# Routed experts without the turn of their activations, with weights loaded for each tile

**Trace summary.** One profiled execution on the slowest core, in us unless ns is written; L12 is line 12 of the kernel. 1 busy time (PEld: TensorE's weight loads), 2 busy tenths in 40 slices (PEclk: granted clock), 3 DMA queues, 4 the chain that ended last, 5 costly groups with the idle time before them and its releaser, 6 DMA issues.

```text
span 1074.9 us, 26031 instructions
## 1 busy us (share of the span) xinstructions
PE 954.3 (89%) x6592; PEld 728.6 (68%) x6593; DVE 733.7 (68%) x2496; ACT 613.1 (57%) x2213; POOL 669.9 (62%) x935
## 2 busy tenths in 40 slices
PE   4988888988888888889769999999999999999987
PEld 2777777777777777777655666666667666776544
DVE  3788888888888988888755344444444444454696
ACT  3667766767677777767532455555555555555211
POOL 1267777777777777777662477677777677777100
PEclk9999999999999999999879899999999999999999
DMA  5511111111111111111315433333333333331794
GB/s 154 200 37 33 36 37 37 33 33 39 36 36 33 39 38 33 39 38 62 110 33 98 99 96 95 95 91 90 94 93 96 93 92 93 93 94 32 273 363 146
DMA packets 91623, 90.43 MB, mean 84 GB/s; under 512 B 21277, under 2 KB 73098, under 8 KB 91204
## 3 DMA queue, kind: packets, MB, share of 16 engines
q1 hardware_dynamic: 71876, 55.07, 18.4%
q0 software_dynamic: 17408, 33.87, 9.6%
q10 hardware_dynamic: 2304, 1.07, 0.6%
HBM read 49.72 MB, written 42.31 MB: 86 GB/s over the span
## 4 chain that ended last, share of the span: by engine, by line
PE 43%; DVE 17%; issue 16%; DMA 12%; POOL 9%; ACT 1%; POOLq 1%; SPq 0%; DVEq 0%; ACTq 0%
DMA x_rows<-payload,slot 11%; PE ps L1071 11%; POOL x_rows L432 9%; PE ps L1082 9%; DVE payload L751 3%; PE ps L1108 3%; PE ps L1066 3%; PE ps L1076 3%; PE ps L1092 3%; PE ps L1098 3%; PE ps L1035 2%; DVE kvbd L677 2%; PE ps L942 2%; DVE w_gu L881 1%; PE ps L1044 1%
## 5 line engine op out<-in xcount | busy, mean ns | idle before, releaser
L443 POOL DMA_INDIRECT y_rows<-y_sb,xin x288 | 283.0, 983 | 141.8 <-issue 80.5
L432 POOL DMA_INDIRECT x_rows<-payload,slot x256 | 251.2, 981 | 132.7 <-DVE slot L762 70.4
L836 DVE TENSOR_TENSOR h<-sg,ps 128x128 f32<-128x128 f32 x288 | 82.6, 287 | 181.6 <-ACT sg L575 181.6
L1071 PE MATMUL ps<-w_gu,xT 128*128 x576 | 175.9, 388 | 8.2 <-issue 8.2
L1082 PEld LDWEIGHTS ps<-w_dn,hT 128*128 128x128 f32 x576 | 94.4, 190 | 105.8 <-ACT hT L580 73.0
L942 PE MATMUL ps<-vt,pT 128*128 128x108 f32 x1024 | 145.6, 287 | 0.0
L580 ACT COPY hT<-ps 128x128 f32<-128x128 f32 x288 | 76.4, 265 | 109.7 <-PE ps L1076 107.4
L942 PEld LDWEIGHTS ps<-vt,pT 128*128 128x128 f32 x1024 | 130.7, 200 | 11.3 <-issue 10.9
L1082 PE MATMUL ps<-w_dn,hT 128*128 x576 | 129.9, 308 | 8.1 <-DVE y_sb L842 6.2
L575 ACT ACTIVATE sg<-ps 128x128 f32<-128x128 f32 x288 | 80.5, 280 | 72.7 <-PE ps L1071 48.8
L842 DVE TENSOR_SCALAR y_sb<-ps,xin 128x128 f32<-128x128 f32 x288 | 99.7, 346 | 24.2 <-PE ps L1082 22.5
(11 more groups left out here) (136 smaller groups left out, 1978.4 us busy)
## 6 DMA issues: line engine op xcount, KB each, us to landing
xin<-x_rows SPq DMA_DIRECT2D x288, 65.0 KB, 1.9
w_gu<-y_rows SPq DMA_DIRECT2D x16, 1024.0 KB, 8.6
y_rows<-y_sb,xin POOLq DMA_INDIRECT x288, 2.3
w_gu<-in_gu SPq DMA_DIRECT2D x2, 2048.0 KB, 10.3
x_rows<-payload,slot POOLq DMA_INDIRECT x256, 2.4
out<-x_all SPq DMA_DIRECT2D x16, 256.0 KB, 5.8
w_dn<-in_dn SPq DMA_DIRECT2D x1, 2048.0 KB, 8.8
ctx_sb<-in_ctxT SPq DMA_DIRECT2D x64, 29.2 KB
```

What stands on the lines that cost most here:

```text
L432: nc.gpsimd.indirect_dma_start(x_rows, bass.IndirectOffsetOnAxis(ap=slot[:, v, k:k + 1], axis=0), payload[:, v, k, :], None).then_inc(sent ...
L443: nc.gpsimd.indirect_dma_start(y_rows, bass.IndirectOffsetOnAxis(ap=xin[:, u, D:D + 1].bitcast(U32), axis=0), y_sb[:, u, :], None, bounds_ ...
L836: nc.vector.tensor_tensor(h[:, u % 2, :], sg[:, u % 2, :], ps_gu[u % 2][:, H:2 * H], ALU.mult).then_inc(h_d[u % PER], 1)
L1071: after(nc.tensor.matmul(ps_gu[u % 2][:, 0:2 * H], xT[:, u % 2, :], w_gu[:, bass.ds(e * (2 * H), 2 * H)], start=True, stop=True), xT_d, n, ...
```

**Starting point.**

- time, median of 3 (lowest, highest): 1079.98 us (1079.21, 1080.19)
- the profiled execution: its own time, its span: 1076.78 us, 1074.9 us
- PE busy: 954.3 us (89%)
- DVE, ACT, POOL busy: 733.7, 613.1, 669.9 us
- stage of tiles and mixed chunks, first tile's turn to last mixed product: 593 to 992.6 us of the span
- in 700 to 800 us of the span: PE, DVE, ACT, POOL busy: 95.8, 47.2, 54.5, 71.0 us
- there: DMA share, rate: 0.35, 93 GB/s
- granted TensorE clock there, over the whole span: 1.00, 0.975

**Reference program.**

```python
# x [64, 128, 128], context [64, 77, 96], 16 heads, 8192 tokens in all
x = x + tanh(g_xattn) * cross_attention(layernorm(x), ctx)

flat = layernorm(x).reshape(8192, 128)
scores = softmax(flat @ router_w.T + router_bias)          # 32 experts
top, idx = top_k(scores, 4);  top = top / top.sum(-1)
h = silu(flat @ gate_w[e].T) * (flat @ up_w[e].T)           # 128 wide, for e in idx
routed = sum(top * (h @ down_w[e].T))                       # over the 4 experts
shared = (silu(flat @ sgate.T) * (flat @ sup.T)) @ sdown.T  # 512 wide
x = x + tanh(g_ffn) * (routed + shared)
```

**Patch.**

- The gate and up products of a tile are now taken with the weights as the stationary operand and the turned tokens as the moving one: two products of 128 columns give gate and up already with the hidden dimension on the partitions. The multiplication writes `hT` directly; `turn_h`, its evacuation and `h` go.
- The gate and up weights no longer stay in SBUF: SyncE loads the 128 x 256 weights of a tile's expert (128 KB) beside each tile's `xin`.
- `down` runs three tiles behind instead of two and its result alternates between two banks; `hT` and `sg` have three buffers. GpSimd waits for each tile's result, no longer for two together.
- Chunks of the shared expert: 1 ahead of the tiles, 10 mixed (4 units in a body; bodies in the pattern with, with, without, the first and last without), 5 behind.
- Padding of 128 rows is written as 16 pieces of 4160 bytes instead of 128 of 520 bytes.
- GpSimd, no longer SyncE, moves the table out and in.

```diff
 CHUNKS = B // 4
-EARLY = 2
-MID = 8
+EARLY = 1
+MID = 10
...
 EAT = 20
-TW = EAT + U3 + 2
+TW = EAT + U3 + 6
 EHALF = 12
 PER = 2
-UNIT_AT = (6, 14)
+DEEP = 3
+UNIT_AT = (1, 5, 9, 13)
 PADS_SP = 16
 NOWHERE = 1 << 20
 C_ID, C_TRI, C_ONE, C_IOTA, C_EOFF, C_T, C_DEST, C_STEP, C_PADD, C_P, C_MASK, C_IND, C_TIND, C_END = (
...
         wkv_sb = sb("wkv_sb", [CKV + 1, 2 * D])
-        w_gu = sb("w_gu", [128, E * 2 * H])
+        moe = sb("moe", [128, 16 * TOPK * D])
+        w_t = moe[:, 0:U3 * 2 * H].rearrange("p (u c) -> p u c", u=U3)
         w_dn = sb("w_dn", [128, E * D])
         x_all = sb("x_all", [128, B * D])
...
         hs = sb("hs", [128, 2, 512])
-        yld = w_gu[:, 0:16 * TOPK * D].rearrange("p (s q k d) -> p s q k d", s=4, q=4, k=TOPK)
+        yld = moe[:, :].rearrange("p (s q k d) -> p s q k d", s=4, q=4, k=TOPK)
         ps = stack.enter_context(nc.psum_tensor("ps", [128, 8, 512], F32))
         bank = [ps[:, i, :] for i in range(8)]
         ps_p, ps_o, ps_f, ps_b = bank[4:8]
-        ps_xT, ps_gu, ps_hT, ps_dn, ps_g, ps_u, ps_y = bank[0], bank[1:3], bank[3], bank[4], bank[5], bank[6], bank[7]
+        ps_xT, ps_gu, ps_dn, ps_g, ps_u, ps_y = bank[0], bank[1:3], bank[3:5], bank[5], bank[6], bank[7]
         ov = ps[:, 5:7, :].rearrange("p b n -> p (b n)")[:, 0:NG * GS].rearrange("p (g c) -> p g c", c=GS)
...
         def bodies(body, fori):
-            body(0, 0, 0, first=True)
-            body(1, 0, 1)
-            with fori(1, MID - 1) as c:
-                body(2 * c, c, 0)
-                body(2 * c + 1, c, 1)
-            body(TG - 2, MID - 1, 0)
-            body(TG - 1, MID - 1, 1, last=True)
+            body(0, first=True)
+            with fori(0, (TG - 4) // 3) as t:
+                body(3 * t + 1, chunk=EARLY + 2 * t)
+                body(3 * t + 2, chunk=EARLY + 2 * t + 1)
+                body(3 * t + 3)
+            with fori(TG - 3, TG - 1) as j:
+                body(j, chunk=EARLY + MID + 1 - TG + j)
+            body(TG - 1, last=True)
         def numbers(eng, numbers_sb, at, n, top):
             return nc.values_load_multi_w_load_instructions(
                 numbers_sb[0:1, bass.ds(at, n)], engines=[eng.engine], min_val=0, max_val=top,
                 skip_runtime_bounds_check_because="the table is computed within its bounds")[1]
+        def padding(first):
+            return x_rows[bass.ds(first, 128), :].rearrange("(p r) d -> p (r d)", r=8)
...
                      B - 4: lambda: sp.dma_start(w[:, W_SG:], wts[:, W_SG:]).then_inc(s_moe, 16),
                      B - 3: lambda: sp.dma_start(w_dn[:, :], dn).then_inc(s_moe, 16)}
...
             def paddings(e):
                 for first in numbers(sp, basei, 4 * e, 4, XROWS - 128):
-                    sp.dma_start(x_rows[bass.ds(first, 128), :], pad[:, :]).then_inc(t_padded, 16)
-            with sp.Fori(0, 2) as e:
+                    sp.dma_start(padding(first), pad[0:16, :, :].rearrange("p r d -> p (r d)")).then_inc(t_padded, 16)
+            with sp.Fori(0, PADS_SP // 4) as e:
                 paddings(e)
-            sp.wait_ge(t_tab, 2)
-            sp.dma_start(tab_dram, tab[0:TG, :]).then_inc(t_store, 16)
-            with sp.Fori(2, PADS_SP // 4) as e:
-                paddings(e)
-            sp.wait_ge(t_store, 16)
-            sp.dma_start(tab_sb[:, :], tab_dram.rearrange("(o n) k -> o (n k)", o=1)).then_inc(t_load, 16)
             sp.wait_ge(t_load, 16)
...
                 sp.wait_ge(sent[u], 64 * (B // 2))
-            def load_tiles(j):
-                firsts = numbers(sp, tab_sb, j * TW, U3, XROWS - 128)
-                for u in range(U3):
+            def load_tiles(j, begin=0, end=U3):
+                firsts = numbers(sp, tab_sb, j * TW + begin, end - begin, XROWS - 128)
+                es = numbers(sp, tab_sb, j * TW + EAT + begin, end - begin + 3, E - 1)
+                for u in range(begin, end):
                     need(sp, y_sent[u], 16 * j)
-                    sp.dma_start(xin[:, u, :], x_rows[bass.ds(firsts[u], 128), :]).then_inc(xin_in[u], 16)
-            load_tiles(0)
+                    sp.dma_start(w_t[:, u, :], gu[:, bass.ds(es[u - begin + 3] * (2 * H), 2 * H)]).then_inc(xin_in[u], 16)
+                    sp.dma_start(xin[:, u, :], x_rows[bass.ds(firsts[u - begin], 128), :]).then_inc(xin_in[u], 16)
+            load_tiles(0, 0, 4)
+            load_tiles(0, 4, U3)
             with sp.Fori(1, TG) as j:
                 load_tiles(j)
...
             pipeline(pool, step)
+            pool.wait_ge(t_tab, 2)
+            pool.dma_start(tab_dram, tab[0:TG, :]).then_inc(t_store, 16)
+            pool.wait_ge(t_store, 16)
+            pool.dma_start(tab_sb[:, :], tab_dram.rearrange("(o n) k -> o (n k)", o=1)).then_inc(t_load, 16)
             def scatter(n, u):
-                if u % 2 == 0:
-                    need_first(pool, y_d[(u + 1) % PER], n[(u + 1) // PER + 2])
+                need_first(pool, y_d[u % PER], n[u // PER + 3])
                 nc.gpsimd.indirect_dma_start(
                     y_rows, bass.IndirectOffsetOnAxis(ap=xin[:, u, D:D + 1].bitcast(U32), axis=0), y_sb[:, u, :], None,
...
-                    firsts = numbers(act, basei, PADS_SP + 2 * n, 4, XROWS - 128)
-                for first in firsts[2 * (n % 2):2 * (n % 2) + 2]:
-                    act.dma_start(x_rows[bass.ds(first, 128), :], pad[:, :]).then_inc(t_padded2, 16)
+                for first in numbers(act, basei, PADS_SP + 4 * n, 4, XROWS - 128):
+                    act.dma_start(padding(first), pad[0:16, :, :].rearrange("p r d -> p (r d)")).then_inc(t_padded2, 16)
                 ssilu(n, n % 4)
...
             def silu(n, u):
                 tile_done(act, gu_p, n, u)
-                nc.scalar.activation(sg[:, u % 2, :], ps_gu[u % 2][:, 0:H], ACT.Silu).then_inc(sg_d[u % PER], 1)
-            def h_turned(n, u):
-                tile_done(act, hT_p, n, u)
-                nc.scalar.copy(hT[:, u % 2, :], ps_hT[:, 0:128]).then_inc(hT_d[u % PER], 1)
-            def mixed_silu(j, k):
-                unit = 4 * (EARLY + j) + k
+                nc.scalar.activation(sg[:, u % DEEP, :], ps_gu[u % 2][:, 0:H], ACT.Silu).then_inc(sg_d[u % PER], 1)
+            def mixed_silu(c, k):
+                unit = 4 * c + k
                 need(act, sg_p, 2 * unit + 1)
                 need(act, hs_d, unit - 1)
                 nc.scalar.activation(ssg[:, k % 2, :], ps_g[:, :], ACT.Silu).then_inc(ssg_d, 1)
-            def body(j, c, half, first=False, last=False):
+            def body(j, first=False, last=False, chunk=None):
                 n = counts(act, j, U3 // PER + 1)
                 for u in range(U3):
                     silu(n, u)
-                    if not (first and u == 0):
-                        h_turned(n, u - 1)
                     if not (last and u >= U3 - 2):
                         evac(n, u + 2)
-                    if u in UNIT_AT:
-                        mixed_silu(c, 2 * half + UNIT_AT.index(u))
+                    if chunk is not None and u in UNIT_AT:
+                        mixed_silu(chunk, UNIT_AT.index(u))
             for u in range(2):
                 evac(counts(act, 0, 1), u)
             bodies(body, act.Fori)
-            h_turned(counts(act, TG - 1, U3 // PER), U3 - 1)
...
             def hidden(n, u):
                 tile_done(dve, sg_d, n, u)
-                nc.vector.tensor_tensor(h[:, u % 2, :], sg[:, u % 2, :], ps_gu[u % 2][:, H:2 * H],
-                                        ALU.mult).then_inc(h_d[u % PER], 1)
+                nc.vector.tensor_tensor(hT[:, u % DEEP, :], sg[:, u % DEEP, :], ps_gu[u % 2][:, H:2 * H],
+                                        ALU.mult).then_inc(hT_d[u % PER], 1)
             def result(n, u):
                 tile_done(dve, dn_p, n, u)
-                nc.vector.tensor_scalar(y_sb[:, u % U3, :], ps_dn[:, 0:D], xin[:, u % U3, D + 1:ROW], None,
+                nc.vector.tensor_scalar(y_sb[:, u % U3, :], ps_dn[u % 2][:, 0:D], xin[:, u % U3, D + 1:ROW], None,
                                         ALU.mult).then_inc(y_d[u % PER], 1)
-            def mixed_hidden(j, k):
-                unit = 4 * (EARLY + j) + k
+            def mixed_hidden(c, k):
+                unit = 4 * c + k
                 need(dve, ssg_d, unit + 1)
                 need(dve, sg_p, 2 * unit + 2)
                 need(dve, sy_p, 4 * (unit - 1))
                 nc.vector.tensor_tensor(hs[:, k % 2, :], ssg[:, k % 2, :], ps_u[:, :], ALU.mult).then_inc(hs_d, 1)
-            def mixed_take(j):
-                c = EARLY + j
+            def mixed_take(c):
                 xs = x_all[:, bass.ds(c * 4 * D, 4 * D)]
                 need(dve, sy_p, 16 * c + 16)
                 nc.vector.scalar_tensor_tensor(out=xs, in0=ps_y[:, :], scalar=tg[:, 1:2], in1=xs,
                                                op0=ALU.mult, op1=ALU.add).then_inc(take_d, 4)
-            def body(j, c, half, first=False, last=False):
```

(149 more changed lines are left out.)

21 lines of the change are left out of this document (9 added, 12 removed).

**Outcome.** Change in run time: -1.6%.

| | before | after |
|---|---|---|
| median (lowest, highest) | 1080.09 us (1079.21, 1081.53), 4 runs | 1063.66 us (1061.56, 1064.64), 4 runs |
| ratio | 1 | 0.9844, 95% interval 0.9824 to 0.9864 |
| profiled execution: own time, span | 1076.78, 1074.9 us | 1061.56, 1059.9 us |

What follows compares the result with a forecast made beforehand. GpSimd's scatters, about 377 us, were taken to bound the stage of tiles. Savings of 22 (stage), 6 (entry) and 5 us (tail) gave 33 us and 1047 us; 1 us for weight transfers made 1048 us, 8 times in 10 between 1032 and 1066.

Steps and rivals of the forecast that it cites:

- the stage: Stage of tiles: bound by GpSimd at about 377 us against today's 399 us, 22 us less although two more chunks are inside.
- the entry: Ahead of the tiles: one chunk of 10.4 us goes, the table and SyncE's loads then decide; counted as 6 us less.
- the tail: Behind the tiles: one chunk goes, VectorE's sums stay, the first waiting for GpSimd's last scatter; 5 us less.
- TensorE's cost of a tile: Stage of tiles: without the turn and the wait for its evacuation, about 0.85 us a tile instead of 1.16, an estimate.
- GpSimd's 1.29 us a scatter: Stage of tiles: GpSimd spends 0.98 + 0.31 = 1.29 us on each scatter, a floor 0.10 us a tile under the old pace.
- GpSimd's 377: Stage of tiles: 288 scatters at 1.29 us need 372 us, with body starts about 377 us; this bounds the stage.
- TensorE's path: Stage of tiles: 288 x 0.85 + 40 x 2.61 = 349 us, with about 12 us for body starts 361 us.
- SyncE, which I had put just below GpSimd: Stage of tiles: two loads a tile with register reads and waits cost SyncE about 1.3 us, 380 us in all, a floor close by.
- The weights' transfers: Stage of tiles: weight transfers that delay tiles add 1 us.

**Why the prediction was right, and where it missed.**

**The direction and the cause were right, the size only by half.** I had forecast 1048 us from 1080, with a range of 1032 to 1066 us; 1063.66 us were measured, at the upper end. The gain is 16.4 us (1.6%) where the sum had promised 32. That it still lies in the range is in part luck: the stage and the entry missed by 14 and 10.5 us, and the tail gave back 6.6 us that I had not counted.

The main cause of the gain is that the tile became cheap for TensorE: under the same placing of the chunks, three bodies of 54 tiles took 80.0 us with the old tile and 71.0 us with the new one. Part of the room that this makes went to two more chunks of the shared expert, one from ahead of the stage and one from behind it. The stage got 8.1 us shorter, the tail behind it 11.6 us, and the entry ahead of it 4.5 us longer. With the new tile and the chunks counted as before (2 ahead, 8 mixed, 6 behind) the kernel took 1073.06 us, 0.6% under the kernel before; with the old tile and the new placing (1, 10, 5) 1090.57 us, 1.1% over; with both 1063.66 us, 1.6% under. So the placing pays only with the new tile. The new tile alone shortened the stage by 14.3 us; that little of it reached the time comes from the entry, which was 10.2 us longer in that run, and from an attention stage that came out 5.2 us longer. With that tile in place, the two chunks brought another 8.0 us on the same stretches: the stage got 6.2 us longer, the entry 5.7 and the tail 8.5 us shorter. (All these runs with the new tile also carry the long paddings and the table moved by GpSimd.)

**TensorE's cost of a tile, put at 0.85 us, was right**: 0.83 us between two units. So was GpSimd's 1.29 us a scatter. Left at 8 mixed chunks, the kernel shows this floor openly: 77 scatters in the stage's last 100 us, TensorE idle for 15 us.

**The stage was the step that failed most in size**: I took 399 us less GpSimd's 377, 22 us; measured like with like (first turned tile to first load of y) it fell from 406.6 to 398.5 us, 8.1 us. Two things were wrong.
- The two ends differed. The 399 us ran to TensorE's last mixed product; the 377 us were GpSimd's scatters without the 8.8 us before the first one (597.2 to 606.0 us) and the 2.2 us after the last (993.6 to 995.7 us). GpSimd's own stretch was 395.6 us, so the proper term was 395.6 - 377, about 19 us.
- The maximum of the engines' totals was taken over the whole stage instead of stretch by stretch. GpSimd's stretch came out at 387.6 us, not 377: it waits in bodies with units, which TensorE needs 26.5 us for while 18 scatters take 23.2 us, and it can't make this up in the bodies without. Three bodies take 70.7 to 72.4 us where 54 scatters take 69.7 us. With half of the scatters left out they still took 70.4 to 70.9 us: in mid-stage TensorE's path is almost as long as GpSimd's. I had put that path at 361 us for the whole stage; with half of the scatters gone, the first to the last copy of a turned tile still took 377.5 us (632.3 to 1009.8). Part of this is the first body, told next; part is the start of each group of three bodies, where TensorE stood still for 1.8 to 2.1 us and then, in most of them, ran its first unit in 1.71 us instead of 0.86, at a granted clock of 0.50. What the scatters still cost on their own is mainly the drain of the last body: 9.7 us less from the last tile's copy to the first load of y.

**SyncE, which I had put just below GpSimd over the whole stage, was the limit at its start.** From the first copy of a turned tile to the first unit, 18 tiles later, the kernel took 30.9 us, the one with the old tile and the same placing 25.4 us. The chain of waits runs over SyncE's two loads a tile and its register reads until 620.7 us, and TensorE waits for tiles. The forecast of about 1.3 us a tile was near: 1.03 us for the two loads and 3 us of register reads for 18 tiles, about 1.2 us. Where SyncE had a longer lead, with two chunks ahead and its first load 8.8 us before the first copy instead of 3.1, the same 18 tiles took 25.6 us.

**The entry went the other way**: forecast 6 us shorter, measured 4.5 us longer (20.4 to 24.9 us). I counted one shared chunk less in front, and nothing for the long paddings and for moving the table with GpSimd. With two chunks ahead the new entry, with these two changes and all of ScalarE's paddings in its first four units, took 30.6 us instead of 20.4; one chunk less then gave 5.7 us back. In long pieces 16 paddings took SyncE 20.3 us to issue, in short ones 10.7 us. With short pieces alone the entry was 20.6 us, and then limited by the table, for whose transfer to DRAM GpSimd waited 9.2 us; with the table put back to SyncE as well it was 20.4 us, limited by the paddings' transfers (the last landed 5.8 us after its issue). So with short pieces the removed chunk is worth nothing: 20.4 us with two ahead as with one. In time the last variant took 1058.64 us, but its interval (0.9779 to 0.9878) overlaps with the kernel's, so that the entry's cost is shown by the traces and not by the times.

**The tail was better than forecast**: 5 us, measured 11.6 (75.8 to 64.2 us). VectorE's sums stay, as I had said; but in the kernel before TensorE's shared products of the last chunks bound the tail's end (the chain of waits ran over them from 1052.7 to 1068.2 us), and with one chunk less that was 0.5 us. VectorE's first sum began at 1001.5 us instead of 1008.0, 58.4 us before the end instead of 66.9.

**The weights' transfers, put at 1 us, were right in kind**: with 8 KB instead of 128 KB a tile the DMA share fell from 0.69 to 0.39 and the time was 1061.68 us; the stage was 2.3 us shorter, no more than it varies without a change.

The sum of the forecast was 33 us less and 1 us more; what was measured on the same stretches is 8.1 + 11.6 - 4.5 - 0.2 = 15.0 us.

**What to carry to other kernels.**

When two engines are nearly equal limits, take the maximum stretch by stretch (bodies with and without extra work, fill and drain), not between the engines' totals: here that is most of the step from 22 us forecast to 8 us found. A third engine can set the pace of the fill alone, as SyncE did in the first body. A step that becomes cheaper pays only down to another engine's floor; beyond it the gain comes from work moved into the room it makes, here 14.3 us of stage for the one and 8.0 us for the other, and the two are to be judged together. Before counting a removed piece of work in front of a stage, look for what else ends last there, transfers above all, and don't put changes made beside it at nothing: here they cost 10 us.

**What the hardware showed that I had not expected.**

Writing a padding as 16 pieces of 4160 bytes instead of 128 of 520 bytes made the issue slower, not faster: 16 of them took SyncE 20.33 us instead of 10.72, while the DMA share was 0.96 at 106 GB/s (575 to 590 us); with short pieces the same 15 us moved 150 GB/s. The packet counts of that time hint at how a piece is cut (kernel after, 572 to 588 us):

```profile
DMA packets 907, 1.77 MB, mean 111 GB/s; under 512 B 488, under 2 KB 488, under 8 KB 904
```

About half of the packets are under 512 bytes and the rest between 2 and 8 KB, as if each piece of 4160 bytes went as a large and a small packet; that this is what makes them slow was not tried. ScalarE's queue carried nothing but its 16 paddings, 256 long pieces after and 2048 short ones before (queue, packets, MB, share of 16 engines' time; before above, after below):

```profile
q10 hardware_dynamic: 2304, 1.07, 0.6%
q10 hardware_dynamic: 512, 1.07, 0.9%
```

So a long piece went as two packets, and the same bytes in fewer packets took the engines more time. By the Trainium skill, "DMA: Bandwidth & Descriptors", section "Specifications", a transfer needs at least 512 B to reach the line rate, and below that the engine reads, modifies and writes. That would make the small remainders costly; no run here separates it.

A transfer of 2.8 KB is not quick beside others: GpSimd waited 4.96 us for the table to reach DRAM beside the long paddings and 9.23 us among the short ones.

TensorE's granted clock fell in the gap that the entry leaves. In 590 to 600 us of the kernel after it was 0.50, that is 1.2 GHz, behind 15 us in which TensorE was busy for only 7.4 us; the first tile's two gate instructions took 0.63 us together, the later ones 0.39. It stayed at 0.50 to 0.51 until 610 us, and a tile took TensorE 1.49 us there instead of 0.83. Yet with the entry's two changes undone, where the clock was 1.00 from 600 to 620 us, the first 18 tiles took 30.2 us instead of 30.9: SyncE's loads held them up at either clock. The columns are the stretch, its length, busy time and count of PE, PEld, DVE, ACT, POOL, the clock, and DMA share and GB/s:

```profile
590.00:600.00 10.00, 4.55 (x18) 3.81 (x19) 2.38 (x6) 1.20 (x5) 0.00 (x0) 0.50 0.44 96
```
